# Transposes and a logits tile inserted between the matmuls of an independent product, and a redistribution of search rounds and second-step products

### What does this kernel compute?

```python
def adj_from_feats(Xa, W1, W2, W3):
    logits = Xa @ W1 @ W2 @ (Xa @ W3).T
    idx = argsort(-logits, axis=1)
    csum = cumsum(softmax(take_along_axis(logits, idx, 1), 1), 1)
    k_i = sum(csum < 0.9, axis=1) + 1            # nucleus of 90%
    keep = ranks(idx) < k_i[:, None]
    return softmax(where(keep, logits, -inf), axis=1)

S = adj + I
Rf, Rb = S / S.sum(1)[:, None], S / S.sum(0)[:, None]
Xf = Xb = Xa = X
for s in range(2):
    A = adj_from_feats(Xa, W1, W2, W3)
    Xf, Xb, Xa = Rf @ Xf, Rb @ Xb, A @ Xa
    Z = Z + Xf @ U1[s] + Xb @ U2[s] + Xa @ U3[s]
out = x + layernorm(X + Z) * gamma + beta
```

### What was edited?

In both steps the eight quarters of a pair's flips are no longer a block of their own: they are issued between the 16 matmuls of the first side product of that pair (`spread` or `second`), at the places in `FLIP_AT`, and the logits of the odd tile four ahead follow at `LOGITS_AT`. This side product now comes ahead of both mixes. In the last pair, which has no side product, the odd tile's flip goes between the matmuls of the even tile's mix. The side products are dealt out by `SIDES`, so that pairs 6 and, in step two, 1 and 3 get another number of them than before. In step two ScalarE makes two whole-row rounds instead of three and VectorE two instead of one (`LIFTS`), and the odd tile's maximum is taken between the two `collect`s of the pair before (`DEFERRED`); `check` and `keep` now stand ahead of the even tile's maximum. The flag is reduced on VectorE itself: four reductions of 32 partitions, one more, a 32 x 32 transpose and a last reduction, in place of GpSimd's reduction over the partitions.

```diff
@@ -24,7 +24,7 @@
 LOW_END = (1 - P_NUC) / N * (1 - 1e-5)
 COARSE = (3, 4)
 FINE = (8, 8)
-LIFTS = (2, 3)
+LIFTS = ((0,) + (2,) * 7, (0,) + (2,) * 7)
 
 
 
@@ -45,16 +45,21 @@
 QT = NT // NQ
 TURNED = 4
 SIDE_FIRST = (4, 4)
+SIDES = ((2, 2, 2, 2, 2, 1, 1, 0), (2, 1, 2, 1, 2, 2, 2, 0))
+
+FLIP_AT = ((1, 3, 5, 7, 9, 11, 12, 13), (0, 1, 2, 3, 6, 7, 8, 9))
+LOGITS_AT = (15, 11)
+LAST_FLIP_AT = (1, 4, 7, 10)
 
 FIRST_BETWEEN = ((1, 1, 3, 0), (0, 0, 0, 4))
-EARLY = (4, 1)
+EARLY = (5, 1)
 FIRST_EARLY = (2, 1)
 
-LIFTS_BEFORE = ({"mix": 1, "turn_mix": 1, "spread": 1, "use_mix": 1}, {"mix": 1, "second": 3})
+LIFTS_BEFORE = ({"mix": 1, "turn_mix": 1, "spread": 1, "use_mix": 1}, {"mix": 1, "odd_mix": 2, "second": 3})
 
 PLACES = ((0, 0, 6), (0, 0, 8))
-CHECK_EARLY = 2
 H2_FIRST = 6
+DEFERRED = (False, True)
 
 OUT_PARTS = ((0, NT // 2 - 1), (NT // 2 - 1, NT - 2), (NT - 2, NT))
 
@@ -95,30 +100,34 @@
     for a in range(0, NT, 2):
         logits = [("logits", t + SLOTS) for t in (a, a + 1) if t + SLOTS < NT]
         mixes = [("mix", a), ("mix", a + 1)]
-        now, side = side[:2], side[2:]
+        now, side = side[:SIDES[step][a // 2]], side[SIDES[step][a // 2]:]
+        host = now[:1] or mixes[:1]
+        HOSTED[(step,) + host[0]] = [a, a + 1] if now else [a + 1]
 
         for logit in logits[:1]:
             tasks.insert(len(tasks) - (EARLY[step] if a else FIRST_EARLY[step]), logit)
         tasks += [("flip", a), ("flip", a + 1)] + logits[1:]
         if step == 0:
+            delayed = [("use_spread", t) for t in summed]
             if a == NT - 2:
-                tasks += mixes + [("turn_" + k, t) for k, t in mixes] + [("next_gk", NQ - 1)]
+                tasks += mixes[:1] + delayed + mixes[1:]
+                tasks += [("turn_" + k, t) for k, t in mixes] + [("next_gk", NQ - 1)]
                 tasks += [("use_" + k, t) for k, t in mixes]
             else:
-                head, rest = staggered(mixes + now)[:2], staggered(mixes + now)[2:]
-                delayed = [("use_spread", t) for t in summed]
-                tasks += head + delayed[:2] + rest[:2] + delayed[2:] + rest[2:]
+                body = staggered(now[:1] + mixes + now[1:])
+                tasks += body[:2] + delayed[:2] + body[2:4] + delayed[2:] + body[4:]
 
             if a == NT - 4:
                 tasks += [("next_gk", q) for q in range(NQ - 1)]
             SUMMED.append(summed)
             summed = [t for _, t in now]
         else:
-            tasks += mixes[:1] + now[:1] + mixes[1:] + now[1:]
+            tasks += now[:1] + mixes + now[1:]
     assert not side
     return tasks
 
 
+HOSTED = {}
 SUMMED = []
 ORDER = [order_of_step(0), order_of_step(1)]
 
@@ -132,8 +141,9 @@
         order.remove(("logits", t + SLOTS))
         order.insert(order.index(("flip", t)) + 1, ("logits", t + SLOTS))
     for kind, t in order:
-        if kind in LIFTS_BEFORE[step]:
-            for _ in range(LIFTS_BEFORE[step][kind]):
+        name = "odd_" + kind if step and kind == "mix" and t % 2 else kind
+        if name in LIFTS_BEFORE[step] and (step, kind, t) not in HOSTED:
+            for _ in range(LIFTS_BEFORE[step][name]):
                 if lifts:
                     tasks.append(lifts.pop(0))
                     if lifts and lifts[0][0] == "steer":
@@ -147,7 +157,7 @@
         if kind == "logits" and t % 2 and t > 1:
             q = t // 2
             tasks.append(("lift_from", q))
-            for k in range(LIFTS[step]):
+            for k in range(LIFTS[step][q]):
                 lifts += [("lift", t - 1, k), ("lift", t, k), ("steer", q, k)]
     return tasks
 
@@ -174,21 +184,24 @@
     pairs = NT // 2
     units = [("max", 0), ("max", 1)]
     close = bracketed if step else list
-    ahead = close(coarse_units(0, coarse, 0))
+    ahead = close(coarse_units(0, coarse, lifts[0]))
     units += ahead[:6] + [("max", 2)] + ahead[6:11] + [("max", 3)] + ahead[11:]
     for q in range(pairs):
-        units += [("collect", 2 * q), ("collect", 2 * q + 1), ("resolve", q)]
+        units += [("collect", 2 * q)]
+        if DEFERRED[step] and q and q + 1 < pairs:
+            units += [("max", 2 * q + 3)]
+        units += [("collect", 2 * q + 1), ("resolve", q)]
         for k in range(coarse, FINE[step]):
             units += [("fine", 2 * q, k), ("fine", 2 * q + 1, k), ("compare", q, k), ("factor", q, k), ("move", q, k)]
         units += [("finish", q)]
-        ahead = close(coarse_units(q + 1, coarse, lifts)) if q + 1 < pairs else []
+        ahead = close(coarse_units(q + 1, coarse, lifts[q + 1])) if q + 1 < pairs else []
         more = q + 2 < pairs
         before, check, after = PLACES[step]
-        units += ahead[:before] + [("max", 2 * q + 4)] * more + ahead[before:check]
-        units += [("check", q), ("keep", q)]
+        units += ahead[:before] + [("check", q), ("keep", q)]
+        units += [("max", 2 * q + 4)] * more + ahead[before:check]
         if step == 0:
             units += [("rowsum", t) for t in SUMMED[q]]
-        units += ahead[check:after] + [("max", 2 * q + 5)] * more + ahead[after:]
+        units += ahead[check:after] + [("max", 2 * q + 5)] * (more and not DEFERRED[step]) + ahead[after:]
     return units
 
 
...
@@ -423,19 +437,6 @@
         y_parts = [(s, k, t) for s in range(2) for k, t in ORDER[s] if k in Y_KINDS[s]]
         turned = [t for k, t in ORDER[0] if k == "spread"]
         panels = [(s, k, t) for s in range(2) for k, t in ORDER[s] if k in ("spread", "second")]
-
-        CHECK_BEFORE, seen, sides = [], 0, 0
-        for s in range(2):
-            for kind, t in ORDER[s]:
-                if kind == "flip" and t % 2 == 0:
-                    seen = s * NT // 2 + t // 2 + 1
-
-                    for m in range(len(CHECK_BEFORE) - min(CHECK_EARLY, sides), len(CHECK_BEFORE)):
-                        CHECK_BEFORE[m] = seen
-                    sides = 0
-                if kind in Y_KINDS[s]:
-                    CHECK_BEFORE.append(seen)
-                    sides += kind in ("use_spread", "second")
 
         block = ctx.enter_context(nc.Block())
 
...
@@ -530,18 +530,11 @@
                     ready += [panel + 2] if panel + 2 < len(panels) else []
                 if kind not in Y_KINDS[s]:
                     continue
-                while checks < CHECK_BEFORE[m]:
-
-                    pool.wait_ge(lost_set, checks + 1)
-                    one = slice(checks, checks + 1)
-                    nc.gpsimd.partition_all_reduce(lost_any[:, one], lost_pair[:, one], P,
-                                                   bass.bass_isa.ReduceOp.max).then_inc(any_set, 1)
-                    checks += 1
-                    if checks == NT:
-                        pool.wait_ge(x1_in, 48)
-                        for i in range(NT):
-                            part = x1r[:, i * D:(i + 1) * D]
-                            nc.gpsimd.tensor_tensor(out=part, in0=part, in1=bet, op=ALU.add).then_inc(xb_set, 1)
+                if m == len(y_parts) - 2:
+                    pool.wait_ge(x1_in, 48)
+                    for i in range(NT):
+                        part = x1r[:, i * D:(i + 1) * D]
+                        nc.gpsimd.tensor_tensor(out=part, in0=part, in1=bet, op=ALU.add).then_inc(xb_set, 1)
                 pool.wait_ge(pool_done, n)
                 pool.wait_ge(pr_free, PRU[(s, kind, t)] + 1)
                 halves = 1 if kind in ("mix", "use_mix") else 2
...
@@ -942,13 +935,46 @@
                                                 start=c == 0, stop=c == KD - 1)
                     last.then_inc(pr_full, 1)
 
-            def product(n, panel, right, width):
+            def product(n, panel, right, width, step, task):
 
                 ring(pr_free, n)
+                flips = [(t, q) for t in HOSTED.get((step,) + task, []) for q in range(4)]
                 for j in range(NT):
                     last = nc.tensor.matmul(pr[:, n % 2, 0:width], panel[:, j * P:(j + 1) * P], right[:, j, 0:width],
                                             start=j == 0, stop=j == NT - 1)
-                last.then_inc(pr_full, 1)
+                    if j == NT - 1:
+                        last.then_inc(pr_full, 1)
+                    if len(flips) == 8 and j in FLIP_AT[step]:
+                        flip_quarter(step, *flips[FLIP_AT[step].index(j)])
+                    if len(flips) == 4 and j in LAST_FLIP_AT:
+                        flip_quarter(step, *flips[LAST_FLIP_AT.index(j)])
+                    if len(flips) == 8 and j == LOGITS_AT[step] and flips[4][0] + SLOTS < NT:
+                        logits(step, flips[4][0] + SLOTS)
+
+            def flip_quarter(step, t, q):
+
+                u = TRU[(step, "flip", t)]
+                if q == 0:
+                    pe.wait_ge(keep_set, step * NT + t + 1)
+                ring(tr_free, u + q)
+                for i in range(4):
+                    j = (4 * q + i) * P
```

(75 more changed lines are left out.)

### Where does the old version spend its time?

The page is one execution under the profiler, slowest core; times in us unless marked ns, Lnnn a source line. Parts: engine busy times, 40 slices in busy tenths (PEclk is TensorE's granted clock), DMA queues, the critical chain, the costliest instruction groups (busy, mean ns, idle before and its releaser), DMA issues.

```text
span 1174.4 us, 13095 instructions
## 1 busy us (share of the span) xinstructions
PE 994.4 (85%) x3847; PEld 660.1 (56%) x3847; DVE 888.2 (76%) x2944; ACT 724.0 (62%) x1489; POOL 149.4 (13%) x173
## 2 busy tenths in 40 slices
PE   3589999591789999989899995999999999999835
PEld 2467776370646666667567461446465555556534
DVE  3469995379957979779798607968697797978698
ACT  3265785436665776767582423948697978888601
POOL 0000000110022112111111100030201120220205
PEclk9879999896899999999999995999999999999968
DMA  9203310120010011010210000111010010120202
GB/s 319 118 0 143 144 72 1 72 108 36 1 36 37 36 37 73 1 72 1 72 37 37 1 1 0 72 73 37 36 37 36 37 37 36 37 72 1 81 1 72
DMA packets 14860, 62.17 MB, mean 53 GB/s; under 512 B 1985, under 2 KB 8385, under 8 KB 8385
## 3 DMA queue, kind: packets, MB, share of 16 engines
q1 hardware_dynamic: 14784, 61.30, 14.0%
HBM read 57.10 MB, written 4.19 MB: 52 GB/s over the span
## 4 chain that ended last, share of the span: by engine, by line
PE 54%; ACT 22%; DVE 18%; issue 4%; DMA 0%; POOLq 0%; DVEq 0%; SPq 0%; POOL 0%; ACTq 0%
PE banks L949 33%; PE banks L1044 6%; PE banks L1000 5%; ACT arena L564 5%; ACT lifted L732 5%; ACT lifted L729 4%; PE banks L1010 4%; ACT arena L811 3%; DVE arena L1158 3%; PE banks L940 3%; DVE nmax L1252 2%; DVE arena L1162 2%; DVE arena L1109 1%; DVE arena L1366 1%; PE banks L897 1%
## 5 line engine op out<-in xcount | busy, mean ns | idle before, releaser
L949 PE MATMUL banks<-arena 128*128 128x512 f32 (+1 forms) x1024 | 335.3, 488 | 2.1 <-ACT arena L564 1.9
L949 PEld LDWEIGHTS banks<-arena 128*128 128x128 f32 x1024 | 193.8, 191 | 146.7 <-issue 127.4
L949 PE MATMUL banks<-Xn,arena 128*128 128x257 f32 (+1 forms) x1024 | 229.5, 383 | 6.6 <-ACT rsums L564 6.6
L949 PEld LDWEIGHTS banks<-Xn,arena 128*128 128x128 f32 x1024 | 193.4, 191 | 47.5 <-issue 20.0
L564 ACT ACTIVATE arena<-banks 128x512 f32<-128x512 f32 (+2 forms) x206 | 100.0, 530 | 143.5 <-PE banks L949 49.9
L549 POOL TENSOR_TENSOR Xb<-Xb,arena 128x256 f32<-128x256 f32 x96 | 94.1, 980 | 592.1 <-ACT arena L564 393.7
L1252 DVE TENSOR_REDUCE nmax<-banks 128x1 f32<-128x2048 f32 x32 | 73.3, 2291 | 124.2 <-PE banks L1000 124.2
L1010 PE MATMUL banks<-ident,arena 128*128 128x128 f32 x512 | 77.8, 297 | 81.7 <-DVE arena L1491 48.1
L729 ACT ACTIVATE lifted<-arena,off 128x2048 uint8<-128x2048 f32 x70 | 139.8, 1997 | 0.8
L732 ACT ACTIVATE lifted<-arena,off 128x2048 uint8<-128x2048 f32 x70 | 139.3, 1990 | 0.0
L1366 DVE MAX8 arena<-mbuf 128x8 f32<-128x64 f32 x1024 | 136.0, 210 | 2.2
(11 more groups left out here) (177 smaller groups left out, 1041.2 us busy)
## 6 DMA issues: line engine op xcount, KB each, us to landing
arena<-in_adj SPq DMA_DIRECT2D x48, 1024.0 KB, 4.9
Xb<-in_x SPq DMA_DIRECT2D x4, 512.0 KB, 8.3
x_scratch<-Xb SPq DMA_DIRECT2D x1, 2048.0 KB, 6.3
arena<-x_scratch SPq DMA_DIRECT2D x1, 2048.0 KB, 9.6
out<-Xb SPq DMA_DIRECT2D x2, 896.0 KB, 4.1
U12s<-in_L_gnn_U SPq DMA_DIRECT2D x4, 256.0 KB, 10.1
U3s<-in_L_gnn_U SPq DMA_DIRECT2D x2, 256.0 KB, 9.3
arena<-in_L_gnn_W SPq DMA_DIRECT2D x1, 256.0 KB, 2.7
```

What stands on the lines that cost most here:

```text
L949: last = nc.tensor.matmul(pr[:, n % 2, 0:width], panel[:, j * P:(j + 1) * P], right[:, j, 0:width], start=j == 0, stop=j == NT - 1)
```

### How long did it take before?

| | |
|---|---|
| time, median of 3 runs | 1174.13 us (1167.85 to 1179.64) |
| profiled execution: time, span | 1176.14 us, 1174.4 us |
| mean granted clock of TensorE | 0.939 |
| TensorE busy | 994.4 us (85%) |
| VectorE busy | 888.2 us (76%) |
| ScalarE busy | 724.0 us (62%) |
| GpSimd busy | 149.4 us (13%) |
| chain that ended last | PE 54%, ACT 22%, DVE 18%, issue 4% |

### What was predicted before the run?

The prediction took TensorE to pace both steps before the change and VectorE to take over step two after it. Sum: 1174 - 15 (step one) - 18 (step two) = 1141 us, 8 times in 10 between 1115 and 1168 us.

### What happened to the run time?

The kernel now needs 2.4% less time.

The changed kernel takes 1147.35 us (median, 1142.21 to 1147.93) against 1173.11 us of the kernel before in the same comparison: ratio 0.9762, 95% interval 0.9727 to 0.9796, so 2.0 to 2.7% faster. The profiled execution took 1146.81 us; its span is 1145.0 us, 29.4 us shorter than that of before. The launches of the kernel before fell into two groups, 1165 to 1169 us and 1174 to 1180 us, and its profile is of the longer group, so a difference from it may hold up to some 10 us over the whole span that are not the change's.

The account below looks back on a forecast made before the run.

Parts of the forecast that it names:

- the 15 us for step one: Step one: transposes between independent matmuls hide waits; at most 28 us can come back over about 400 us, 15 taken.
- the 18 us for step two: Step two: 10 to 15 us over seven pairs plus some 6 more in the last pair, taken as 18.
- Hidden waits: Flips in both steps: transposes between independent matmuls hide TensorE's waits for ScalarE's copies, 1.77 us in one gap.
- The waits feared: Step one: in-order waits for keep and the logits' PSUM banks, now inside a product, keep part of the 28 us.
- Step two's pairs: Step two: VectorE takes over the pace, 50 to 51 us a pair after 52.5, saving 10 to 15 us over seven pairs.
- TensorE's lighter average load: Step two: twelve second products spread over seven pairs cut TensorE's work to roughly 46 us a pair, so VectorE takes over.
- The last pair: End of step two: its search had waited for three ScalarE rounds, so it gains some 6 us more.
- The end: After the last flips at 1141.4 us: some 33 us remain, which the change hardly touches.
- ScalarE: Step two: ScalarE gets lighter by one round and is not the limit.
- such a stall of TensorE inside a product: Step two: late odd maximum delays ScalarE's copy, TensorE stalls; 56 us a pair, about 1184 us; slower by over 1%: 0.09.

### Why was the prediction right in sum and wrong in its parts?

The forecast was 1141 us with a range of 1115 to 1168; the kernel took 1147.35 us, from 1173.11. Direction, range and cause hold; that the sum came within 7 us is in part luck, since the errors of its parts cancel. By the two profiles (29.4 us between them) the 15 us for step one were 29.6 with the gap behind it, the 18 us for step two were 6.2 (13.0 in six pairs less 6.8 in the last), and the end and the start, put at nothing, cost 5.1 and 1.2. **The main cause is that the transposes of a finished pair no longer stand as a block in which TensorE waits for ScalarE's copies.** With everything else of the change kept and only the block put back, the kernel took 1171.43 us: 24.1 us of the 25.8 us are lost again. The block does better with step one's side products dealt as before, 1164.76 us; against that form the insertion is worth 17.4 us and the rest of the change some 8.

**Hidden waits: right.** As a block, the eight quarters and the logits tile behind them took 10.2 us in a pair of step one; between the matmuls of an independent product a quarter takes 0.43 us and the whole 5.8 us. Over four pairs the transposes waited 9.9 us for ScalarE's copies as a block and not at all when inserted; `use_spread` then waited 2.8 us for a copy, which it did not with the block. Part of the gain in such a pair is the clock. In the block eight transposes took 1.04 us at the start and 1.97 us at the end, where the granted clock averaged 0.63 over 4.4 us, a mixture of the 1.2 and the 2.4 GHz level, after a stretch of transposes and waits. With the transposes inserted, the changed kernel's step one shows 1.00 from 400 to 500 us. Over the whole of step one the difference is small, 0.98 against 0.97, as the changed kernel loses the clock at another place. There TensorE had waited 3.81 us, with only four transposes in the 5 us ahead of the wait; the clock then stood at 0.50, the 1.2 GHz level, and four matmuls took 3.78 us that took 1.88 elsewhere at 1.00. TensorE's timeline and a window of the changed kernel:

```profile
589.90 3.78 PE L1054 MATMUL banks<-U3s,XT 128*128 128x512 f32 x4 [3.81 <-ACT XT L557]
```

```profile
590.00:595.00 5.00, 3.68 (x4) 1.08 (x4) 3.73 (x22) 4.97 (x11) 0.00 (x0) 0.50 0.00 0
```

The Trainium skill (TensorE: Matmul & The Clock Gate, Part 4: PE-mode transpose) says that transposes do not count as busy for the clock in the same way as matmuls; the fall inside the block agrees with it, but the waits stand in the same stretch, no run here parts the two, and the place just shown has the fall with a wait and hardly any transposes.

**Step one: term too small.** The forecast took 15 us out of at most 28, holding back the rest for in-order waits that a product would now have inside. Step one gained 25.5 us from its first keep to its last (367.4 to 341.9), and 4.1 us more before the first keep of step two. The waits feared were small: TensorE's idle time in this stretch fell from 26.0 us to 14.2, against 24.5 with the block. Insertion alone accounts for 11.4 of the 25.5 us. The other 14.1 us were there with the block as well, and 13.0 of them also with the old deal of side products; moving the flag to VectorE in the kernel before brought 1.5 us there. What is left is the new order, the side product ahead of both mixes with the logits one place earlier, or keep ahead of the even tile's maximum; these were not tried apart. The trace of the block with the old deal shows where the time went: with the same number of matmuls TensorE waited 4.2 us instead of 9.6 for ScalarE's copies of finished products, and it was busy for 334.6 us instead of 341.3, the logits tiles for 23.2 instead of 26.8.

**Step two's pairs: right.** The forecast was 50 to 51 us a pair set by VectorE, 10 to 15 us over seven pairs. Six pairs took 306.6 us, 51.1 each, after 319.6; VectorE was busy 93.9 us and TensorE 88.2 in the 100 us from 900 on. Only 3.0 of the 13.0 us are the insertion's: with the block put back the six pairs took 309.6 us. The other 10.0 come from the rest of the change, which was not taken apart here. The forecast's reason was half right. The forecast laid the handing over of the pace to TensorE's lighter average load, roughly 46 us a pair, and it was busy for 46.8; but with two second products in each of six pairs, as before, the pairs still took 50.6 to 50.9 us and the kernel 1148.84 us, with TensorE 98% busy beside VectorE. With the transposes inserted the load fits in either way.

**The last pair: wrong sign.** The forecast gave it 6 us less, because its search had waited for three ScalarE rounds. It went from 39.9 to 46.7 us, 6.8 more. That wait lay ahead of the stretch; inside it VectorE was busy 36.9 of 39.9 us and had next to no slack, and in the changed kernel, with one more whole-row round and the flag's reductions, it was busy 43.3 of 46.7: the added work was paid in full.

**The end: wrongly left out.** "Hardly touched" was the forecast for what follows the last keep; it grew from 30.8 to 35.9 us. A second product now runs until that keep, and the loads of the residual and of beta wait for its panel's space, so GpSimd's sixteen additions start only at 1117.46 us, 8.4 us after the last keep instead of 1.5. On the timeline, the load of the residual in the changed kernel, which before the change was issued 38 us ahead of the last keep and now 1.3 us, the additions and one of VectorE's closing operations:

```profile
1107.80 0.42 SPq L487 DMA_DIRECT2D arena<-x_scratch  x1
...
1117.46 12.96 POOL L537 TENSOR_TENSOR arena<-arena 128x256 f32<-128x256 f32 x16 [7.04 <-DMA arena<-x_scratch]
...
1124.58 0.94 DVE L1519 SCALAR_TENSOR_TENSOR Xb<-Xb,mv,arena 128x256 f32<-128x256 f32 x1
...
1133.54 0.47 DVE L1519 SCALAR_TENSOR_TENSOR Xb<-Xb,mv,arena 128x256 f32<-128x256 f32 x1
```

and of the kernel before:

```profile
1145.15 11.52 POOL L544 TENSOR_TENSOR arena<-arena 128x256 f32<-128x256 f32 x16 [7.05 <-issue]
...
1158.53 0.47 DVE L1504 SCALAR_TENSOR_TENSOR Xb<-Xb,mv,arena 128x256 f32<-128x256 f32 x1
```

The closing operation takes 0.94 us while GpSimd adds and 0.47 us after it; before the change GpSimd was done 1.9 us before the line shown, now it is at work until 1130.4 us. With the products dealt as before, the end fell to 31.9 us, but the additions then fell into the last search and cost 4.2 us there. The Trainium skill (SBUF — State Buffer, SBUF: two separate sides) says that VectorE and GpSimd share one pair of ports as an exclusive lock, which an operation of VectorE with two SBUF inputs takes part in. The durations agree: the closing operations and the short rounds have two SBUF inputs.

**ScalarE: right in the forecast, for a narrower reason.** "Lighter by one round and not the limit" holds. Yet with the third round put back under the same order the kernel took 1180.23 us, 32.9 us more: VectorE waited 43.2 us in five pairs for its threshold, and TensorE up to 9.6 us inside a product for a copy. The forecast had named such a stall of TensorE inside a product as the way to a slower kernel, with 56 us a pair and 1184 us in all; this run took 55.6 us a pair. The stall is real, and the move of the round is what keeps it away.

The flag alone, with the additions of beta moved as in the change, gave 1170.08 us in the kernel before, ratio 0.9984 (0.9947 to 1.0022): no gain that can be told. There VectorE's waits for it, 6.26 us in one pair, were in the main slack. What the flag is worth in the changed kernel, where VectorE sets the pace of step two, was not tried.

### What carries over to other kernels?

When an engine must wait for another's copies in short steps, put these steps between pieces of independent work; judge it by the time of the whole block, waits and slower clock included, not by the busy time of its instructions. Such an insertion ties three in-order lists together, so the engine that answers must have room in its own list at these places, or the product stalls. Price the last pair and the end of a step by themselves: work moved onto an engine is free where it waits and is paid in full where it is alone, and a product moved late holds up every load that needs its space.

### What did the runs show of the hardware?

- With the transposes as a block, the clock granted to TensorE fell to 0.63 on average over 4.4 us inside a pair that was otherwise at 0.99 to 1.00, after transposes with waits of 0.3 to 1.8 us between them; the eight transposes there took 1.97 us instead of 1.04 and the logits 2.63 instead of 1.99.
- In the changed kernel it stood at 0.50 from 590 to 600 us, after a wait of 3.81 us and with another of 2.90 between, with only four transposes in the 5 us ahead; four matmuls of 128x512 took 3.78 us instead of 1.88.
- A VectorE operation with two SBUF inputs of 128x256 took 0.91 to 0.94 us beside GpSimd's additions and 0.47 to 0.48 us alone.
- One search round a pair moved from VectorE to ScalarE cost 32.9 us though no engine was busy for over 84% of the stretch: the waits in line, not the load of an engine, set the pace.
